# Increments of the tensor engine: drains behind the products of 32 images, and two gate banks in the expert stage

## The chip, the cores and the metric

The kernel runs on one core of one Trainium2 chip. The metric is the device time of one execution in microseconds; the time of the kernel before is the median of three runs. The trace is of one profiled execution. PE is the tensor engine, ACT the scalar engine, DVE the vector engine, POOL the general engine (GpSimd), SP the engine that issues most DMAs.

## The reference, cut to what matters

The input x is 32 images of 64 channels and 48 x 48 = 2304 pixels. Each image goes through a similarity product of all its pixels with one another; its pixels are then the nodes of a graph with 262144 edges and self loops (attention over the edges gives each node a gate), and the two best of four experts are applied to each node.

```python
# for each image, after a layer norm over the channels:
xn = xf / nrm[:, None, :]
s = jax.nn.relu(jnp.einsum('bcp,bcq->bpq', xn, xn)) ** GAMMA      # 2304 x 2304, GAMMA = 2
g = jnp.einsum('oc,bcp->bop', Wc, xf) + bc[None, :, None]
out = jnp.einsum('bpq,bcq->bcp', s, g)                            # added to x
# then over the nodes (after a layer norm): attention over the edges, scores, the best two experts
alpha = ee / (denom[dst] + 1e-16)
agg = jax.ops.segment_sum(h[src] * alpha[:, :, None], dst, num_segments=M)
for ei in range(NUM_EXPERTS):
    g = jnp.where(topk_i == ei, w, 0.0).sum(-1)
    hh = jax.nn.gelu(x @ W1[ei] + b1[ei], approximate=False)
    out = out + g[..., None] * (hh @ W2[ei] + b2[ei])
```

## The kernel before

Every engine has its own program, and they meet at semaphores. An instruction of PE raises one when it is done (`then_inc`), and other engines wait for its count (`wait_ge`; `at_least` is a wait that is left out where the count is not positive). The stages in order of time are these. A sort of the edges fills the span up to 1382 us. Then PE, ACT and DVE work through the 32 images, while POOL gathers rows of finished images for the edges, 128 nodes with each indirect DMA, in eight groups (`gather` L1075, `group` L1089); a group begins once the images that it needs have been written to memory (L1091 to L1093). After the last group come the scans over the edges. The last stage goes through the 32 images again with the experts, and POOL gathers the scans' results (R, L1133) beside it, 18 DMAs for an image.

**An image** is 45 steps (`body`, L1219). The 2304 columns are taken in five chunks (four of 512 columns and one of 256), and the rows in nine pairs of 128 pixels. Step t forms the gram of one pair with one chunk: for each of the two halves a product of the high parts (L1228) and one with the low parts (L1229), four products and four weight loads. The last of them raises `pe_gram`. ACT takes the gram out of its bank with a Relu (rel, L1396), ACT or DVE squares it (L1401, L1584), and `values` (L1198) multiplies the square of step t - 3 (LAG) into the accumulator of its chunk with four matmuls at L1209 (two as the program writes them, each run in two parts); each step's `values` raises `pe_acc`. Two gram banks alternate: the gram of step t waits for rel of step t - 2. The waits of `values` for squares (L1202, L1203) stand behind the gram of the step in PE's program, and everything on PE runs in that order.

Four helpers put the other products of an image between its steps, all in one bank, `misc`: `pre` (L1146, layer norm and values' rows), `turn` (L1160, transposes of the normed pixels, 8, 8 and 2 of them), `post` (L1172) and `tokens` (L1187). Each is called three times for an image, and the last product of a call raises its semaphore. ACT and DVE wait for all of these counts; DVE's `sums` (L1540) takes a finished chunk out of its accumulator, ACT at L1400 and DVE at L1583 wait for `pe_acc` before a slot of squares is written again (five SLOTS).

**The last stage** has 12 steps for an image (`combine` on PE, L1292): three chunks of 2 x 384 columns, four experts each. A step is `up` (the first expert layer, L1301, two banks), Gelu on ACT (hid, L1464), `gb` (the gates spread over the hidden rows, L1309, one bank pair), the product of the two on DVE (hg, L1823, two slots) and `down` (L1276, the second layer, into `eacc`), one step later. `pe_up`, `pe_gb` and `pe_dn` are raised each step. In PE's order step i is: wait for Gelu i - 2, up(i); wait for hg i - 1, gb(i); wait for hg i - 1, down(i - 1).

Of the kernel before, what the change touches and what calls it, by code (L numbers as in the profile page):

```python
# [18 lines left out]
ALU = mybir.AluOpType  # L19
# [547 lines left out]
def flow(nc, n, Wc, bc, Wg, att_s, att_d, b_gat, gamma, beta, W1, b1, W2, b2):  # L567
# [34 lines left out]
    with ExitStack() as ctx, ExitStack() as early, ExitStack() as late:  # L602
# [140 lines left out]
        hg = ph("hg", [HID, 2, 2, EW])  # L743
        res = ph("res", [P, 2, HALF])
        up = [late.enter_context(nc.psum_tensor(f"up{i}", [P, 2, 512], F32)) for i in range(2)]
        gb = late.enter_context(nc.psum_tensor("gb", [P, 2, 512], F32))
# [90 lines left out]
        pe_gb = sem("pe_gb")  # L837
# [299 lines left out]
        def _(pe):  # L1137
# [8 lines left out]
            def pre(b, par, i):  # L1146
# [6 lines left out]
                for s in range(s0, s0 + k):  # L1153
                    for h in range(2):
                        rows = slice(h * C, (h + 1) * C)
                        last = pe.matmul(misc[:, h, (s - s0) * P:(s - s0 + 1) * P], xh[rows, par, s * P:(s + 1) * P], wpre[rows, :],
                                         start=True, stop=True)
                last.then_inc(pe_pre, 1)

            def turn(b, i):  # L1160
# [7 lines left out]
                for q in range(q0, q0 + k):  # L1168
                    last = pe.transpose(bank[:, (q - q0) * P:(q - q0 + 1) * P], tw[:, q, :, :].rearrange("p a c -> p (a c)"), ident16[:, :])
                last.then_inc(pe_tr, 1)  # L1170

            def post(b, par, i):  # L1172
# [7 lines left out]
                for s in range(s0, s0 + k):  # L1180
                    for h in range(2):
                        rows = slice(h * C, (h + 1) * C)
                        last = pe.matmul(misc[:, h, (s - s0) * PW:(s - s0 + 1) * PW], x2[rows, par, s * P:(s + 1) * P], wpost[rows, :],
                                         start=True, stop=True)
                last.then_inc(pe_post, 1)

            def tokens(b, i):  # L1187
# [6 lines left out]
                for s in range(s0, s0 + k):  # L1194
                    last = pe.transpose(misc[:, i % 2, (s - s0) * P:(s - s0 + 1) * P], t2[:, s, :, :].rearrange("p a c -> p (a c)"), n.ident[:, :])
                last.then_inc(pe_tt, 1)

            def values(b, par, u):  # L1198
# [9 lines left out]
                for j in (0, 1):  # L1208
                    last = pe.matmul(acc[(par + c) % 2][j * C:(j + 1) * C, 0:w], gT[:, par, 2 * k + j, :], s2[:, u % SLOTS, j * w:(j + 1) * w],  # L1209
                                     start=k == 0, stop=k == PAIRS - 1)  # L1210
                last.then_inc(pe_acc, 1)
# [7 lines left out]
            def body(b, par, nth, before, more):  # L1219
                pe.wait_ge(l_in[par], 32 * (nth + 1))  # L1220
                for t in range(STEPS):
# [4 lines left out]
                    for j in (0, 1):  # L1226
                        pixels = slice((2 * k + j) * P, (2 * k + j + 1) * P)
                        pe.matmul(bank[:, j, 0:w], hl[:, par, pixels], hl[:, par, o:o + w], start=True, stop=False)  # L1228
                        last = pe.matmul(bank[:, j, 0:w], lh[:, par, pixels], hl[:, par, o:o + w], start=False, stop=True)  # L1229
                    last.then_inc(pe_gram, 1)  # L1230
# [29 lines left out]
            pe.transpose(up[0][0:HID, 0, 0:NX], b1r[:, :], n.ident[0:NX, 0:NX]).then_inc(pe_b, 1)  # L1260
# [15 lines left out]
            def down(b, par, i, opening):  # L1276
# [575 lines left out]
```

## Time and profile before

| what | value |
|---|---|
| median of 3 runs (9693.49 to 9716.93) | 9710.2 us |
| the profiled execution's own time | 9711.95 us |
| its span | 9710.1 us |
| PE busy | 4430.3 us, 46% |
| weight loads of PE | 1419.2 us, 15% |
| DVE busy | 4179.3 us, 43% |
| ACT busy | 2871.0 us, 30% |
| POOL busy | 3400.5 us, 35% |
| granted clock of PE, mean | 0.697 |

Busy time is summed over the span; weight loads overlap products. A matmul's end in the trace is modelled, its start is not. The granted clock is the share of full speed: 1.00 is 2.4 GHz and 0.50 is 1.2 GHz, and a stretch between them held both. An idle time in square brackets stands ahead of an instruction and names what released it; "issue" means nothing that the profile shows, "remote" a signal whose sender it cannot place.

### The profile page before, as it was taken

What the parts mean: (1) busy time and instruction counts of PE and PEld (TensorE: products, weight loads), DVE (VectorE), ACT (ScalarE), POOL (GpSimd) and SP (SyncE); (2) the same over time, 40 slices, a digit from 0 to 9 for tenths busy, and PEclk for the clock granted to TensorE, in tenths of its full rate; (3) what the DMA queues carried; (4) which work ended last, traced back from release to release, by engine and by line L of the source; (5) the groups of instructions that cost most, each with busy time, mean ns of one, the idle gap of its engine ahead of it and who ended that gap; (6) DMA issues with size and microseconds to landing.
All of it is one profiled execution on the core that took longest, in us unless ns stands there. A gap on an engine that the chain in (4) does not pass through costs nothing. (4 is left out here: it accounts for less than half of the span.)

```text
span 9710.1 us, 67440 instructions
## 1 busy us (share of the span) xinstructions
PE 4430.3 (46%) x19408; PEld 1419.2 (15%) x19408; DVE 4179.3 (43%) x4795; ACT 2871.0 (30%) x3766; POOL 3400.5 (35%) x3444
## 2 busy tenths in 40 slices
PE   0011039991111111111179219999991004767778
PEld 0011013320000000000023003333330001111112
DVE  8999965540000000000035105555558963444445
ACT  0000057760000000000057107777771102333333
POOL 2000000007666766667610760000007864333331
PEclk9855569995555555555589559999995555666667
DMA  0000001111111111111111111101013331111111
GB/s 38 0 0 0 17 16 33 29 27 18 19 22 18 20 17 19 26 18 20 17 24 30 25 15 31 30 26 33 25 30 114 122 97 23 44 43 36 44 36 46
DMA packets 287256, 303.47 MB, mean 31 GB/s; under 512 B 178301, under 2 KB 242024, under 8 KB 286184
## 3 DMA queue, kind: packets, MB, share of 16 engines
q1 hardware_dynamic: 145848, 226.51, 7.7%
q0 software_dynamic: 107840, 72.05, 5.6%
q10 hardware_dynamic: 33280, 1.18, 0.2%
q8 instruction: 167, 2.74, 0.1%
q14 instruction: 121, 0.99, 0.0%
HBM read 139.76 MB, written 140.87 MB: 29 GB/s over the span
## 5 line engine op out<-in xcount | busy, mean ns | idle before, releaser
L1080 POOL DMA_INDIRECT rows<-htab_d,cidx x2624 | 2719.0, 1036 | 1063.7 <-issue 885.3
L1584 DVE TENSOR_TENSOR s<-rel 128x1024 f32<-128x1024 f32 (+1 forms) x960 | 1071.1, 1118 | 4194.7 <-issue 2230.9
L1396 ACT ACTIVATE rel<-gram 128x1024 f32<-128x1024 f32 (+1 forms) x1440 | 1344.9, 940 | 3691.1 <-remote 2449.4
L1228 PE MATMUL gram<-hl 128*128 128x512 f16 (+1 forms) x2880 | 1088.5, 383 | 1809.9 <-issue 1439.3
L1209 PE MATMUL acc<-s,gT 128*64 128x512 f32 (+1 forms) x5760 | 1576.4, 610 | 136.6 <-issue 136.5
L1229 PE MATMUL gram<-hl,lh 128*128 128x512 f16 (+1 forms) x2880 | 1078.8, 379 | 0.2 <-issue 0.2
L1093 POOL DMA_INDIRECT adh<-htab_d,heads x8 | 7.7, 965 | 2762.7 <-DMA htab_d<-hx 2761.0
L1823 DVE TENSOR_TENSOR hg<-gb,hid 128x768 f32<-128x768 f32 x384 | 367.5, 957 | 897.8 <-ACT hid L1464 649.3
L1228 PEld LDWEIGHTS gram<-hl 128*128 128x128 f16 x2880 | 289.2, 100 | 2869.6 <-issue 2218.5
L1464 ACT ACTIVATE hid<-up,b1t 128x768 f32<-128x768 f32 x384 | 342.7, 901 | 1111.2 <-PE up L1301 618.5
L1133 POOL DMA_INDIRECT R<-seg_d,nidx x576 | 550.1, 955 | 191.9 <-issue 168.3
L241 PE MATMUL turned<-ident,edges 128*128 128x128 f32 x544 | 99.8, 365 | 1006.5 <-DVEq L358 1006.5
L1301 PE MATMUL up<-tne,w 64*128 64x384 f32 x1536 | 511.7, 755 | 0.6 <-DVEq L1724 0.6
L1309 PE MATMUL gb<-ge,pick 8*128 8x384 f16 x768 | 257.2, 426 | 515.5 <-DVE hg L1823 372.0
L1401 ACT ACTIVATE s<-rel 128x1024 f32<-128x1024 f32 (+1 forms) x480 | 466.4, 972 | 20.1
L1289 PE MATMUL eacc<-hg,w 128*64 128x384 f32 x1536 | 466.1, 697 | 0.8 <-DVE hg L1823 0.8
L1045 POOL MEMSET mean<- 64x64 f32 x1 | 0.1, 145 | 1271.8 <-POOLq L90 1271.8
L308 DVE TENSOR_TENSOR edges<-edges 128x2048 f32<-128x2048 f32 (+1 forms) x204 | 412.0, 2020 | 34.1 <-ACT edges L259 27.0
L1209 PEld LDWEIGHTS acc<-s,gT 128*64 128x64 f32 x5760 | 307.8, 141 | 763.5 <-issue 729.3
L309 DVE TENSOR_TENSOR edges<-edges 128x2048 f32<-128x2048 f32 (+1 forms) x204 | 410.5, 2012 | 0.0
L259 ACT ACTIVATE edges<-turned 128x1024 f32<-128x1024 f32 x68 | 67.7, 1023 | 934.8 <-PE turned L241 934.7
L1229 PEld LDWEIGHTS gram<-hl,lh 128*128 128x128 f16 x2880 | 292.8, 102 | 158.7 <-issue 29.7
(330 smaller groups left out, 3925.0 us busy)
## 6 DMA issues: line engine op xcount, KB each, us to landing
rows<-htab_d,cidx POOLq DMA_INDIRECT x2624
raw_d<-rows POOLq DMA_DIRECT2D x32, 984.0 KB
got<-raw_d SPq DMA_DIRECT2D x32, 984.0 KB
seg_d<-got SPq DMA_DIRECT2D x32, 984.0 KB, 3.9
lh<-hl SPq DMA_DIRECT2D x64, 288.0 KB
x_d<-x SPq DMA_DIRECT2D x32, 576.0 KB
tn_d<-tf SPq DMA_DIRECT2D x32, 576.0 KB
tne<-tn_d SPq DMA_DIRECT2D x32, 576.0 KB
```

The source lines that it names most:

```text
L308: dve.tensor_tensor(lo, a, b, ALU.min)
L309: step(dve.tensor_tensor(hi, a, b, ALU.max))
L1080: pool.indirect_dma_start(out=rows[:, c % 2, j, :], out_offset=None, in_=n.htab, in_offset=bass.IndirectOffsetOnAxis(ap=cidx[:, c % 2, j:j ...
L1133: pool.indirect_dma_start(out=R[:, par, j, :], out_offset=None, in_=n.seg, in_offset=bass.IndirectOffsetOnAxis(ap=nidx[:, par, j:j + 1], a ...
L1209: last = pe.matmul(acc[(par + c) % 2][j * C:(j + 1) * C, 0:w], gT[:, par, 2 * k + j, :], s2[:, u % SLOTS, j * w:(j + 1) * w], start=k == 0 ...
L1228: pe.matmul(bank[:, j, 0:w], hl[:, par, pixels], hl[:, par, o:o + w], start=True, stop=False)
L1229: last = pe.matmul(bank[:, j, 0:w], lh[:, par, pixels], hl[:, par, o:o + w], start=False, stop=True)
L1289: last = pe.matmul(bank[h * C:(h + 1) * C, 0:EW], w2[:, k, :], hg[:, (i + 0) % 2, h, :], start=False, stop=k == NX - 1)
L1301: last = pe.matmul(up[i % 2][:, h, 0:EW], w1[rows_, k, :], tne[rows_, par, cp * EW:(cp + 1) * EW], start=True, stop=True)
L1396: act.activation(rel[:, t % RELS, 0:2 * w].rearrange("p (j x) -> p j x", j=2), gram[(par + t) % 2][:, :, 0:w], ACT.Relu, scale=1.0 / SPLIT ...
L1401: act.activation(s2[:, t % SLOTS, 0:2 * w], rel[:, t % RELS, 0:2 * w], ACT.Square).then_inc(a_s2, 1)
L1584: dve.tensor_tensor(s2[:, t % SLOTS, 0:2 * w], rel[:, t % RELS, 0:2 * w], rel[:, t % RELS, 0:2 * w], ALU.mult).then_inc(v_s2, 1)
```

## The change

In the images, the increment is taken off the last product of gram, pre, turn, post and tokens. A drain of PE is put behind the product, and the drain raises the semaphore. The values raise theirs only at the end of a chunk, by a drain too; the semaphore then counts chunks, `sums` on DVE counts so too, and the waits of ACT and DVE ahead of a slot of squares are removed. In the last stage up has one bank and gb two, hg has three slots, gb comes before up, and down runs two steps behind instead of one. `pe_gb` is gone, `pe_dn` is raised at the end of a chunk, and DVE's product waits for Gelu alone. The waits on PE follow: gb(i) waits for hg i - 2, up(i) for Gelu i - 1. DVE's `sums` of that stage move one step later.

```diff
@@ the banks and slots of the last stage
-        hg = ph("hg", [HID, 2, 2, EW])
+        hg = ph("hg", [HID, 3, 2, EW])
-        up = [late.enter_context(nc.psum_tensor(f"up{i}", [P, 2, 512], F32)) for i in range(2)]
-        gb = late.enter_context(nc.psum_tensor("gb", [P, 2, 512], F32))
+        up = late.enter_context(nc.psum_tensor("up", [P, 2, 512], F32))
+        gb = [late.enter_context(nc.psum_tensor(f"gb{i}", [P, 2, 512], F32)) for i in range(2)]
@@ pre on PE; turn, post and tokens in the same way
-                        last = pe.matmul(misc[:, h, (s - s0) * P:(s - s0 + 1) * P], xh[rows, par, s * P:(s + 1) * P], wpre[rows, :],
+                        pe.matmul(misc[:, h, (s - s0) * P:(s - s0 + 1) * P], xh[rows, par, s * P:(s + 1) * P], wpre[rows, :],
                                          start=True, stop=True)
-                last.then_inc(pe_pre, 1)
+                pe.drain().then_inc(pe_pre, 1)
@@ values on PE
-                last.then_inc(pe_acc, 1)
+                if k == PAIRS - 1:
+                    pe.drain().then_inc(pe_acc, 1)
@@ body on PE
-                        last = pe.matmul(bank[:, j, 0:w], lh[:, par, pixels], hl[:, par, o:o + w], start=False, stop=True)
-                    last.then_inc(pe_gram, 1)
+                        pe.matmul(bank[:, j, 0:w], lh[:, par, pixels], hl[:, par, o:o + w], start=False, stop=True)
+                    pe.drain().then_inc(pe_gram, 1)
@@ down on PE
-                    last = pe.matmul(bank[h * C:(h + 1) * C, 0:EW], w2[:, k, :], hg[:, (i + 0) % 2, h, :], start=False, stop=k == NX - 1)
-                last.then_inc(pe_dn, 1)
+                    last = pe.matmul(bank[h * C:(h + 1) * C, 0:EW], w2[:, k, :], hg[:, i % 3, h, :], start=False, stop=k == NX - 1)
+                if k == NX - 1:
+                    last.then_inc(pe_dn, 1)
@@ combine on PE
+                    if i == 0:
+                        pe.wait_ge(gl_in[par], 96 * (nth + 1))
                     if before or i >= 2:
-                        pe.wait_ge(a_hid, b * ESTEPS + i - 1)
+                        pe.wait_ge(v_hg, b * ESTEPS + i - 1)
+                    for h in (0, 1):
+                        o = h * HALF + cp * EW
+                        pe.matmul(gb[i % 2][:, h, 0:EW], pick[:, k, :], g[0:2 * NX, par, o:o + EW], start=True, stop=True)
+                    if before or i >= 1:
+                        pe.wait_ge(a_hid, b * ESTEPS + i)
                     for h in (0, 1):
                         rows_ = slice(h * C, (h + 1) * C)
-                        last = pe.matmul(up[i % 2][:, h, 0:EW], w1[rows_, k, :], tne[rows_, par, cp * EW:(cp + 1) * EW], start=True, stop=True)
+                        last = pe.matmul(up[:, h, 0:EW], w1[rows_, k, :], tne[rows_, par, cp * EW:(cp + 1) * EW], start=True, stop=True)
                     last.then_inc(pe_up, 1)
-                    if i == 0:
-                        pe.wait_ge(gl_in[par], 96 * (nth + 1))
-                    if before or i >= 1:
-                        pe.wait_ge(v_hg, b * ESTEPS + i)
-                    for h in (0, 1):
-                        o = h * HALF + cp * EW
-                        last = pe.matmul(gb[:, h, 0:EW], pick[:, k, :], g[0:2 * NX, par, o:o + EW], start=True, stop=True)
-                    last.then_inc(pe_gb, 1)
-                    if i:
-                        down(b, par, i - 1, not before)
+                    if i >= 2:
+                        down(b, par, i - 2, not before)
                     elif before:
-                        down(b - 1, 1 - par, ESTEPS - 1, False)
+                        down(b - 1, 1 - par, ESTEPS - 2 + i, False)
             mix(pe, combine)
-            down(B - 1, 1, ESTEPS - 1, False)
+            for i in (ESTEPS - 2, ESTEPS - 1):
+                down(B - 1, 1, i, False)
@@ squares on ACT; on DVE in the same way
                         act.wait_ge(a_rel, STEPS * b + t + 1)
-                        at_least(act, pe_acc, STEPS * b + t - SLOTS + 1)
@@ the product hg on DVE
-                    dve.wait_ge(pe_gb, b * ESTEPS + i + 1)
-                    if before or i >= 2:
-                        dve.wait_ge(pe_dn, b * ESTEPS + i - 1)
-                    dve.tensor_tensor(hg[:, i % 2, :, :], gb[:, :, 0:EW], hid[:, i % 2, :, :], ALU.mult).then_inc(v_hg, 1)
-                    if before and i == 1:
+                    dve.tensor_tensor(hg[:, i % 3, :, :], gb[i % 2][:, :, 0:EW], hid[:, i % 2, :, :], ALU.mult).then_inc(v_hg, 1)
+                    if before and i == 2:
```

## Rows read from the trace of the kernel before

**Rows 1.** Busy time by stage: stretch, length, each engine's busy time (instructions), clock, DMA.

```profile
1382.00:2154.00 772.00, 743.44 (x3794) 242.90 (x3792) 420.73 (x477) 553.55 (x773) 0.00 (x0) 1.00 0.10 27
2154.00:4909.00 2755.00, 436.41 (x1119) 112.29 (x1115) 126.31 (x142) 164.87 (x227) 1911.68 (x2021) 0.52 0.13 19
4909.00:5350.00 441.00, 411.34 (x2098) 135.67 (x2098) 230.32 (x264) 305.30 (x432) 0.19 (x1) 0.97 0.11 29
...
5792.00:7320.00 1528.00, 1440.90 (x7385) 476.36 (x7383) 813.56 (x932) 1067.93 (x1510) 1.21 (x2) 0.98 0.10 29
...
8015.00:9710.00 1695.00, 1187.62 (x4028) 315.43 (x4028) 738.64 (x1440) 523.99 (x575) 560.48 (x607) 0.65 0.18 39
```

**Rows 2.** Waits of the whole run: engine, line, releaser, total, times, longest.

```profile
POOL adh L1093 <- DMA htab_d<-hx: 2761.0, 3, 1527.0
```

**Rows 3.** Timeline of one full-rate step: start, duration, engine, line, operation, idle before.

```profile
6501.90 0.39 PE L1228 MATMUL gram<-hl 128*128 128x512 f16 x1
...
6502.56 0.38 PE L1229 MATMUL gram<-hl,lh 128*128 128x512 f16 x1
...
6502.87 1.08 PE L1209 MATMUL acc<-s,gT 128*64 128x512 f32 x4
6503.05 1.02 ACT L1396 ACTIVATE rel<-gram 128x1024 f32<-128x1024 f32 x1 [0.74 <-PE gram L1229]
...
6503.88 0.39 PE L1228 MATMUL gram<-hl 128*128 128x512 f16 x1
```

**Rows 4.** Busy time by stage, of L1228 alone: PE, weight loads, clock, DMA.

```profile
1382.00:2154.00 772.00, 270.00 (x751) 73.15 (x750) 1.00 0.10 27
2154.00:4909.00 2755.00, 123.16 (x216) 27.32 (x216) 0.52 0.13 19
4909.00:5350.00 441.00, 149.02 (x414) 40.66 (x414) 0.97 0.11 29
...
5792.00:7320.00 1528.00, 519.68 (x1449) 141.63 (x1448) 0.98 0.10 29
```

**Rows 5.** Waits of the stretch 2154 to 4909 us.

```profile
ACT rel L1396 <- remote: 2007.0, 79, 66.2
```

**Rows 6.** Timeline of ACT in a gather stretch, 2450 to 2585 us.

```profile
2461.64 1.02 ACT L1396 ACTIVATE rel<-gram 128x1024 f32<-128x1024 f32 x1 [21.38 <-remote]
...
2528.84 1.02 ACT L1396 ACTIVATE rel<-gram 128x1024 f32<-128x1024 f32 x1 [65.09 <-issue]
...
2551.24 1.02 ACT L1396 ACTIVATE rel<-gram 128x1024 f32<-128x1024 f32 x1 [19.54 <-issue]
2579.29 0.60 ACT L1396 ACTIVATE rel<-gram 128x512 f32<-128x512 f32 x1 [27.03 <-remote]
```

**Rows 7.** Timeline of PE in a gather stretch, inside one turn.

```profile
2424.44 0.22 PE L1169 MATMUL misc<-ident,tw 128*128 128x128 f16 x1 [1.29 <-issue]
2427.24 0.27 PE L1169 MATMUL misc<-ident,tw 128*128 128x128 f16 x1 [2.58 <-issue]
```

**Rows 8.** Waits of the last stage, 8015 to 9710 us.

```profile
ACT hid L1464 <- remote: 462.8, 45, 22.1
...
DVE hg L1823 <- remote: 155.2, 25, 24.3
```

**Rows 9.** Timeline of the last stage: two steps near 9066, then two near 9684.

```profile
9065.96 1.65 PE L1301 MATMUL up<-tne,w 64*128 64x384 f32 x4
...
9069.77 1.65 PE L1301 MATMUL up<-tne,w 64*128 64x384 f32 x4
...
9682.88 0.90 ACT L1464 ACTIVATE hid<-up,b1t 128x768 f32<-128x768 f32 x1 [1.30 <-PE up L1301]
...
9683.99 0.30 PEld L1301 LDWEIGHTS up<-tne,w 64*128 64x128 f32 x4 [0.60 <-ACT hid L1464]
9683.99 0.92 PE L1301 MATMUL up<-tne,w 64*128 64x384 f32 x4
...
9686.05 0.30 PEld L1301 LDWEIGHTS up<-tne,w 64*128 64x128 f32 x4 [0.60 <-ACT hid L1464]
```

More of the change, by code:

```diff
@@ L836, in flow @@
         a_hid = sem("a_hid")
-        pe_gb = sem("pe_gb")
         v_hg = sem("v_hg")
@@ L1168, in turn @@
                 for q in range(q0, q0 + k):
-                    last = pe.transpose(bank[:, (q - q0) * P:(q - q0 + 1) * P], tw[:, q, :, :].rearrange("p a c -> p (a c)"), ident16[:, :])
-                last.then_inc(pe_tr, 1)
+                    pe.transpose(bank[:, (q - q0) * P:(q - q0 + 1) * P], tw[:, q, :, :].rearrange("p a c -> p (a c)"), ident16[:, :])
+                pe.drain().then_inc(pe_tr, 1)
             def post(b, par, i):
@@ L1182, in post @@
                         rows = slice(h * C, (h + 1) * C)
-                        last = pe.matmul(misc[:, h, (s - s0) * PW:(s - s0 + 1) * PW], x2[rows, par, s * P:(s + 1) * P], wpost[rows, :],
+                        pe.matmul(misc[:, h, (s - s0) * PW:(s - s0 + 1) * PW], x2[rows, par, s * P:(s + 1) * P], wpost[rows, :],
                                          start=True, stop=True)
-                last.then_inc(pe_post, 1)
+                pe.drain().then_inc(pe_post, 1)
             def tokens(b, i):
@@ L1194, in tokens @@
                 for s in range(s0, s0 + k):
-                    last = pe.transpose(misc[:, i % 2, (s - s0) * P:(s - s0 + 1) * P], t2[:, s, :, :].rearrange("p a c -> p (a c)"), n.ident[:, :])
-                last.then_inc(pe_tt, 1)
+                    pe.transpose(misc[:, i % 2, (s - s0) * P:(s - s0 + 1) * P], t2[:, s, :, :].rearrange("p a c -> p (a c)"), n.ident[:, :])
+                pe.drain().then_inc(pe_tt, 1)
             def values(b, par, u):
@@ L1208, in values @@
                 for j in (0, 1):
-                    last = pe.matmul(acc[(par + c) % 2][j * C:(j + 1) * C, 0:w], gT[:, par, 2 * k + j, :], s2[:, u % SLOTS, j * w:(j + 1) * w],
+                    pe.matmul(acc[(par + c) % 2][j * C:(j + 1) * C, 0:w], gT[:, par, 2 * k + j, :], s2[:, u % SLOTS, j * w:(j + 1) * w],
                                      start=k == 0, stop=k == PAIRS - 1)
-                last.then_inc(pe_acc, 1)
+                if k == PAIRS - 1:
+                    pe.drain().then_inc(pe_acc, 1)
             pe.wait_ge(x_in[0], 64)
@@ L1259, in _ @@
             pe.wait_ge(ew_in, 160)
-            pe.transpose(up[0][0:HID, 0, 0:NX], b1r[:, :], n.ident[0:NX, 0:NX]).then_inc(pe_b, 1)
+            pe.transpose(up[0:HID, 0, 0:NX], b1r[:, :], n.ident[0:NX, 0:NX]).then_inc(pe_b, 1)
             pe.wait_ge(v_set, 1)
@@ L1463, in combine @@
                         act.wait_ge(v_hg, b * ESTEPS + i - 1)
-                    act.activation(hid[:, i % 2, :, :], up[i % 2][:, :, 0:EW], ACT.Gelu, bias=b1t[:, i % NX:i % NX + 1]).then_inc(a_hid, 1)
+                    act.activation(hid[:, i % 2, :, :], up[:, :, 0:EW], ACT.Gelu, bias=b1t[:, i % NX:i % NX + 1]).then_inc(a_hid, 1)
                     if ahead >= 1:
@@ L1540, in sums @@
             def sums(b, par, nth, c):
-                dve.wait_ge(pe_acc, STEPS * b + PAIRS * (c + 1))
+                dve.wait_ge(pe_acc, NCH * b + c + 1)
                 if c == 0:
@@ L1582, in body @@
                         dve.wait_ge(a_rel, STEPS * b + t + 1)
-                        at_least(dve, pe_acc, STEPS * b + t - SLOTS + 1)
                         dve.tensor_tensor(s2[:, t % SLOTS, 0:2 * w], rel[:, t % RELS, 0:2 * w], rel[:, t % RELS, 0:2 * w], ALU.mult).then_inc(v_s2, 1)
@@ L1609, in _ @@
             dve.wait_ge(pe_b, 1)
-            dve.tensor_copy(b1t[:, :], up[0][0:HID, 0, 0:NX]).then_inc(v_set, 1)
+            dve.tensor_copy(b1t[:, :], up[0:HID, 0, 0:NX]).then_inc(v_set, 1)
             done = [1]
@@ L1807, in sums @@
             def sums(b, par, nth, cp):
-                dve.wait_ge(pe_dn, b * ESTEPS + (cp + 1) * NX)
+                dve.wait_ge(pe_dn, b * ECH + cp + 1)
                 if cp == 0 and (not isinstance(nth, int) or nth):
@@ L1819, in combine @@
                     dve.wait_ge(a_hid, b * ESTEPS + i + 1)
-                    dve.wait_ge(pe_gb, b * ESTEPS + i + 1)
-                    if before or i >= 2:
-                        dve.wait_ge(pe_dn, b * ESTEPS + i - 1)
-                    dve.tensor_tensor(hg[:, i % 2, :, :], gb[:, :, 0:EW], hid[:, i % 2, :, :], ALU.mult).then_inc(v_hg, 1)
-                    if before and i == 1:
+                    dve.tensor_tensor(hg[:, i % 3, :, :], gb[i % 2][:, :, 0:EW], hid[:, i % 2, :, :], ALU.mult).then_inc(v_hg, 1)
+                    if before and i == 2:
                         sums(b - 1, 1 - par, nth - 1 + par, ECH - 1)
-                    if i % NX == 1 and i > 1:
+                    if i % NX == 2 and i > 2:
                         sums(b, par, nth, i // NX - 1)
```

## Prediction, made before the change was run

> **What bounds the kernel now.** I read the busy time by stage first, because the page's shares are a mean over stages with different limits. [rows 1] has three kinds of stretch. In three of them (1382 to 2154, 4909 to 5350, 5792 to 7320) PE is busy 743 of 772, 411 of 441 and 1441 of 1528 us, at a granted clock of 0.97 to 1.00, the upper level (2.4 GHz), and POOL does nothing. Between them POOL gathers: PE is busy 436 of 2755 us at 0.52, near the lower level (1.2 GHz). The last stage has PE busy 1188 of 1695 us at 0.65. Why the fast stretches cannot be hidden stands in the waits of the whole run [rows 2]: POOL's gather of heads waits 2761 us, 3 times, for rows that only finished images write; its longest wait, 1527 us, is the last fast stretch itself. So 772 + 441 + 1528 = 2741 us of image work lie on the path, and there PE sets the pace. [rows 3] has three full columns of that work: a step of 1.98 us (gram starts 6501.90 and 6503.88), four gram products, then four value products (acc) 0.31 us after the last gram's start, then the next gram. ACT waits 0.74 us for PE in that step, not PE for ACT.
>
> The gather stretches need the counts of [rows 4] and the waits of [rows 5]. There 216 gram products, 108 steps, get done in 2755 us, against 1449 in the last fast stretch. ACT's rel waits 2007 us in 79 waits there for something that the profile cannot place, up to 66.2 us. ACT's timeline shows its size [rows 6]: rel comes 67.2 us after the one before when a step and two turns lie between (16 + 32 PE instructions, weight loads counted), 22.4 us for a step alone, 28.05 us for a step and a short turn (16 + 4). All three give 1.40 us for each PE instruction, with or without an increment (a turn of 16 instructions has one). PE's own timeline shows transposes in the middle of one turn that start 2.8 us apart, with no semaphore between them [rows 7]. [rows 1] has POOL's pace: 2755 us for 2021 instructions, 1.36 us each. So one PE instruction gets through per POOL gather: a limit on throughput, not a late signal.
>
> **Drains in the images.** Every image has 45 gram ends, 5 chunk ends of the values and 12 ends of pre, turn, post and tokens: 62 drains, 1984 in all. What they cost counts in the fast stretches. By [rows 4] those hold 751 + 414 + 1449 = 2614 first gram products, two a step: 1307 steps, or 29 images of 45; the other drains there are 17 x 29 = 493.
> The gram drain stands on the path: behind it wait the values of step t-3, already computed, and behind them the next gram. Today the values start 0.31 us after the last gram product starts (6502.56 to 6502.87), before its modelled end at 0.38; the signal reaches ACT 0.49 after that start (rel at 6503.05). After the drain PE has to begin anew. No row shows PE starting after its own end; the nearest is PE after a signal of ACT: hid ends at 9682.88 + 0.90 = 9683.78, up's weights start at 9683.99, so 0.21 us [rows 9]. Ends: least, the modelled end and an instant start, 0.38 - 0.31 = 0.07; most, the signal at 0.49, a start of 0.21, and 0.21 again since the two waits of values now come after the drain and not beside the products: 0.91 - 0.31 = 0.60. A gain is excluded: a PE that has waited for its end starts nothing sooner than one that has not. I take the middle of 0.38 and 0.49, plus 0.21, less 0.31: 0.33 us, since the PE row after ACT is the one that shows this engine starting. 1307 x 0.33 = 431 us.
> For the other 493 I take 0.30 (their products are shorter, and the restart is the same), with the same ends: 148 us.
> Some of it could lie beside waits: PE's idle time for ACT in these stretches is small, as 1441 of 1528 us are busy. Nothing covers it.
>
> In the gather stretches the drain empties PE before the next step may issue. Instructions stay as many, so 1.40 us each stays; at worst each drain misses one turn of POOL's, 1.40 x 62/45 = 1.9 us a step of 22.4, 9 of the 108 steps, which the last fast stretch then does at 2.3 us: 20 us. The other end is nothing; I take 12.
> The page "TensorE: Matmul & The Clock Gate" of the Trainium skill (Part 2, step by step) says that the end of one product overlaps the fill of the next, and its latency formulas put the overlap at about 166 ns at the upper clock; my estimate from that page is 1800 x 0.166 = 300 us lost, by which the sum would be 10,024 us, and it speaks against the change. The trace agrees as far as acc starts ahead of the modelled end of gram.
>
> **Fewer increments and waits.** The chunk semaphore falls from 45 to 5 increments an image and ACT and DVE lose one wait a step. rel(t) already waits for gram(t), which PE issues after values(t-4), so the wait dropped has always been met: nothing. "TensorE: Matmul & The Clock Gate" (Part 3, the cost) gives 26.3 ns for an increment; my estimate, 40 x 32 + 384 + 288 fewer increments, is 51 us gained, by which the sum would be 10,252 us. No run here shows that: at full rate gram and acc follow each other without such a gap.
>
> **The last stage.** PE's instructions are the same; the order becomes gb(i), up(i), down(i-2), with one up bank, two gb banks, three hg slots. At the lower clock the step is 3.81 us (up at 9065.96 and 9069.77) [rows 9], and PE never rests. The new wait is up(i) for Gelu(i-1), and behind it queue up(i) and down(i-2); it has 0.90 + 0.21 us to get through, beside down and gb, 3.81 - 1.65 = 2.2 us of PE work. It is covered. At the upper clock (step 2.06, up at 9683.99 and 9686.05) the cover is 2.06 - 0.92 = 1.14 against 1.11: just covered, and only after the R gathers have ended. What is lost is running ahead: after a stall two Gelus can be ready today, then only one. By [rows 8] ACT's hid waits 45 times for what the profile cannot place, 462.8 us, and DVE's hg 25 times, 155.2. Worst: one Gelu and its start (1.11) after each of 45 stalls, plus a second: 90 us lost. Best: DVE's 155 us go with the gb wait that it loses. But the stall is PE's pace beside R gathers, as above, and up's signal now comes behind gb. I take 0.
>
> **Sum.** The profiled execution took 9711.95 us, 1.85 beyond its span and 1.8 above the median; 9712 + 431 + 148 + 12 + 0 = 10,303, so 10,300 us. With the ends: 9712 + 0.07 x 1800 - 155 = 9683 and 9712 + 0.60 x 1800 + 20 + 90 = 10,902; the terms do not all lie at one end, and 9,850 to 10,800 is this case's range.
>
> **Rivals.** *Drains set the images free of the gather* (the other side, faster). If what is late beside POOL were only the arrival of a product's increment, a drain might signal in time, and images would run beside the gather: the fast stretches of 441 and 1528 us vanish into it, and the first grows by the drains of its 375 steps and 142 others, 375 x 0.33 + 142 x 0.30 = 166 us: 9712 - 441 - 1528 + 166 = 7,909, about 7,900. It decides at whether a drain is through in under 1.4 us per instruction of its step. For it: the releaser that the profile cannot name, 2007 us. Against it: transposes stall with no increment between them, and PE stops issuing. 0.13.
> *The change doesn't do what it says*: increments are as late as before, since a drain waits for the same completions. That is contained in the forecast, which gives the gather nothing back.
> *The restart is free*: PE goes on at the product's end, 0.07 us; 9712 + 0.07 x 1800 = 9,838, or down to no change where the gap of 0.31 already holds the end. 9,700 to 9,850; 0.10, a fifth of it faster, half same, the rest slower.
> *The last stage's unplaced waits were order, not pace*: then 463 + 155 = 618 us go and pay for the drains: 10,303 - 618 = 9,685, from 9,600. Decided by whether hid's 45 waits shrink. 0.04, faster mostly.
> *The clock falls*: the drains rest PE each step, and the fast stretches, now at 0.97 to 1.00, fall to the lower level, where gram and acc products take about twice as long (gb and up of the two clocks, 1.65 against 0.92). All steps: 2741 more, 9712 + 2741 x 0.9 + 590 = 12,800, 0.03; the short steps of each image alone (9 of 45, about 1.1 us more each over 29 images): 290 more, 10,600, 0.05. "TensorE: Matmul & The Clock Gate" (a second failure mode of the gate) tells of a kernel that rests briefly between groups of products and swings between the levels; no fast stretch here shows it yet.
>
> **How the numbers follow.** Forecast 0.65, free restart 0.10, last stage 0.04, short steps 0.05, all steps 0.03, set free 0.13. About 0.3% is what a measurement of this kernel can tell from no change. Faster: 0.13 + 0.04 + 0.02 = 0.19. Same 0.05. Slower: 0.65 + 0.08 + 0.03 = 0.76. The range leaves out "set free", "all steps" and the lower part of "last stage", 0.19 together: 9,680 to 10,800.
>
> **What would show it.** Right: the last fast stretch longer by 0.30 to 0.35 us a step, the step 2.3 us, acc 0.6 to 0.7 us after the last gram's start, PEclk still 0.97 or more; rel still 22.4 us apart beside the gather; the last stage within 60 us of 1695. Wrong: rel a few us apart beside POOL's gather (set free); acc at 0.38 (free restart); gram of 0.6 us in fast stretches (clock); a last stage under 1600 or over 1790 us.

## The result and the profile after

The changed kernel takes 10,213.96 us (median of 8 runs, 10,176.92 to 10,235.99) against 9,709.58 us for the kernel before on the same chip: 1.0524 times, 95% interval 1.0503 to 1.0546. The forecast was 10,300 us, range 9,680 to 10,800. The profiled execution has a span of 10,188.5 us, 478 more than before.

The first view is the busy time by stage, with the stretches cut at the same events as in [rows 1]. The columns are the stretch, its length, the busy time of PE, weight loads, DVE, ACT and POOL with their instructions, the clock, the share of DMA and GB/s.

```profile
1382.00:2316.00 934.00, 783.15 (x3786) 250.91 (x3786) 420.03 (x476) 562.41 (x771) 0.00 (x0) 0.99 0.08 22
2316.00:5074.00 2758.00, 392.29 (x1083) 103.47 (x1083) 126.53 (x142) 164.05 (x227) 1917.17 (x2021) 0.52 0.13 19
5074.00:5615.00 541.00, 440.29 (x2132) 141.90 (x2133) 230.59 (x264) 311.76 (x432) 0.00 (x0) 0.97 0.09 24
...
6059.00:7892.00 1833.00, 1508.22 (x7303) 487.83 (x7303) 805.84 (x919) 1076.08 (x1495) 0.28 (x1) 0.98 0.08 23
...
8588.00:10188.00 1600.00, 1107.76 (x4032) 298.56 (x4032) 740.97 (x1440) 527.48 (x575) 565.23 (x607) 0.70 0.19 41
```

The three fast stretches grew by 162, 100 and 305 us, 567 in all (5792 to 7320 became 6059 to 7892). PE has nearly as many products in them as before (13,221 against 13,277). Its busy time is 136 us longer, of which 1307 x 0.07 = 91 us are the modelled ends of gram that the values used to cover; the rest of the growth is idle time between its products. The clock there is still 0.97 to 0.99, the upper level. The stretch beside the gather is 2758 us against 2755, with 2166 PE instructions and weight loads against 2234. The last stage is 95 us shorter. The waits of the whole run say the same: what [rows 2] had as 2761.0 us is now this.

```profile
POOL adh L1092 <- DMA htab_d<-hx: 3329.5, 3, 1833.0
```

The timeline of two full-rate steps, to be read against [rows 3]:

```profile
6999.52 0.39 PE L1228 MATMUL gram<-hl 128*128 128x512 f16 x1 [0.23 <-issue]
...
7000.17 0.38 PE L1229 MATMUL gram<-hl,lh 128*128 128x512 f16 x1
7000.69 1.02 ACT L1397 ACTIVATE rel<-gram 128x1024 f32<-128x1024 f32 x1 [1.70 <-PEq L1230]
...
7000.87 1.08 PE L1208 MATMUL acc<-s,gT 128*64 128x512 f32 x4 [0.32 <-issue]
...
7001.89 0.39 PE L1228 MATMUL gram<-hl 128*128 128x512 f16 x1
...
7002.54 0.38 PE L1229 MATMUL gram<-hl,lh 128*128 128x512 f16 x1
...
7003.14 1.08 PE L1208 MATMUL acc<-s,gT 128*64 128x512 f32 x4 [0.21 <-DVE s L1583]
```

From the start of the last gram product to the values it was 0.31 us; now it is 0.70 (7000.17 to 7000.87) and 0.60 (7002.54 to 7003.14), and these two forms make up most steps. The step is 2.37 us (6999.52 to 7001.89), where it was 1.98. The signal to ACT hardly moved: 0.52 us after the last product's start, 0.49 before; its sender is now PE's sequencer (PEq), so the drain.

Beside the gather, ACT's timeline answers to [rows 6]:

```profile
2586.36 1.02 ACT L1397 ACTIVATE rel<-gram 128x1024 f32<-128x1024 f32 x1 [21.38 <-PEq L1230]
...
2652.89 1.02 ACT L1397 ACTIVATE rel<-gram 128x1024 f32<-128x1024 f32 x1 [64.42 <-PEq L1230]
...
2676.02 1.02 ACT L1397 ACTIVATE rel<-gram 128x1024 f32<-128x1024 f32 x1 [20.27 <-PEq L1230]
2704.05 0.60 ACT L1397 ACTIVATE rel<-gram 128x512 f32<-128x512 f32 x1 [27.00 <-PEq L1230]
```

The distances are 66.5, 23.1 and 28.0 us, where they were 67.2, 22.4 and 28.05. So no more steps get through there than before. The products themselves are not what is held: the one whose signal releases rel at 2586.36 had started 18.9 us earlier, all four of its gram within 1.3 us.

```profile
2566.20 0.61 PE L1228 MATMUL gram<-hl 128*128 128x512 f16 x1
...
2567.46 0.63 PE L1229 MATMUL gram<-hl,lh 128*128 128x512 f16 x1
```

In the last stage, the waits that answer to [rows 8]:

```profile
ACT hid L1464 <- PE up L1309: 487.0, 254, 3.2
ACT hid L1464 <- remote: 479.2, 49, 24.9
...
PE up L1309 <- ACT hid L1464: 383.4, 70, 24.8
```

DVE's 155.2 us for an unplaced signal are gone (it no longer waits for gb), though its wait for Gelu rose from 649.3 to 709.9 us. ACT's are not gone. PE's wait for hg ahead of gb, 372.0 us in the page of the kernel before, has become a wait for Gelu ahead of up:

```profile
L1309 PE MATMUL gb<-ge,pick 8*128 8x384 f16 x768 | 257.2, 426 | 515.5 <-DVE hg L1823 372.0
```

### The profile page after: what moved, and what is told of

It is laid out like the page before. It is cut to its first block, busy times and chain, and to the rows that moved or that the text cites. A ratio compares the mean times of both kernels' runs of the same rounds, so it can differ in the third digit from the quotient of the medians.

```text
span 10188.5 us, 67616 instructions
## 1 busy us (share of the span) xinstructions
PE 4455.5 (44%) x19408; PEld 1424.5 (14%) x19408; DVE 4183.9 (41%) x4795; ACT 2911.2 (29%) x3766; POOL 3414.1 (34%) x3444
## 4 chain that ended last, share of the span: by engine, by line
issue 45%; PEldq 12%; PE 8%; PEld 7%; another core or an unknown queue 5%; POOL 5%; ACT 3%; DVE 1%; DMA 0%; ACTq 0%; SPq 0%; DVEq 0%; POOLq 0%
PEldq L1230 9%; POOL rows L1079 5%; PE up L1309 3%; PEld acc L1208 3%; PE eacc L1289 3%; PEld gram L1229 2%; PEld gram L1228 1%; PE gb L1304 1%; ACT rel L1397 1%; ACT hid L1464 1%; PEld misc L1182 1%; PEld misc L1155 1%; PEldq L1202 1%; ACT hl L1356 1%
## 5 line engine op out<-in xcount | busy, mean ns | idle before, releaser
L1208 PE MATMUL acc<-s,gT 128*64 128x512 f32 (+1 forms) x5760 | 1536.3, 608 | 2248.6 <-issue 2089.8
L1228 PE MATMUL gram<-hl 128*128 128x512 f16 (+1 forms) x2880 | 1093.1, 384 | 934.0 <-issue 920.5
L1208 PEld LDWEIGHTS acc<-s,gT 128*64 128x64 f32 x5760 | 330.8, 141 | 2915.3 <-issue 2673.8
L1819 DVE TENSOR_TENSOR hg<-gb,hid 128x768 f32<-128x768 f32 x384 | 367.4, 957 | 800.0 <-ACT hid L1464 709.9
L1309 PE MATMUL up<-tne,w 64*128 64x384 f32 x1536 | 472.2, 701 | 420.5 <-ACT hid L1464 383.4
L1228 PEld LDWEIGHTS gram<-hl 128*128 128x128 f16 x2880 | 287.4, 100 | 2030.5 <-issue 1181.8
L1289 PE MATMUL eacc<-hg,w 128*64 128x384 f32 x1536 | 444.6, 668 | 0.6 <-DVE hg L1819 0.6
```

What stands on the lines that cost most here:

```text
L1309: last = pe.matmul(up[:, h, 0:EW], w1[rows_, k, :], tne[rows_, par, cp * EW:(cp + 1) * EW], start=True, stop=True)
```

## The experiments

Each kernel ran beside the kernel before on the same chip; the median of that was 9,636 to 9,657 us there, and ratios are to it.

**1. The drains in the images alone.** Every line of the diff in pre, turn, post, tokens, values, gram and their waits; the last stage of before.

> The drains in the images alone, with the last stage of the kernel before. Theory: the drains cost all that the three fast stretches grew by in the changed kernel, 162 + 100 + 306 us, and some 5 us beside the gather, and the last stage stays at 1695 us: 573 us over the kernel before, about 10,283 us. Rival: the two parts are not independent, and the last stage also gets shorter when only the images have drains (it starts from another state of PE): then about 10,190 us with a last stage near 1600.

1.0573 times, interval 1.0552 to 1.0594: 10,200.91 against 9,639.59 us, 561 us more. The waits for images are 954, 539 and 1835 us, as in the changed kernel to 3 us. The drains cost what the fast stretches grew by.

**2. The new last stage alone.**

> The new last stage alone, with the images of the kernel before. Theory: the last stage takes 1600 us instead of 1695 on its own account, so 9,615 us, with a granted clock of about 0.70 instead of 0.65 in that stage. Rival: the 95 us were a chance of one profiled execution or came from the drains: 9,710 us.

0.9935 times, 0.9914 to 0.9956: 9,584.22 against 9,639.59 us, 55 us less on median. The gain is the stage's own, but less than the 95 us between the two profiles, so it lies between the two expectations.

**3. Fewer increments, no drains.** The cut shows PE's side; the waits of ACT and DVE ahead of a slot go as in the change, and `sums` counts chunks.

```diff
-                last.then_inc(pe_acc, 1)
+                if k == PAIRS - 1:
+                    last.then_inc(pe_acc, 1)
```

> Fewer increments and no drain: the values raise their semaphore at the end of a chunk, by the last product itself, and ACT and DVE lose their waits for it; all else as before. Theory: nothing waited for those increments, 9,710 us within 20. Rival: each increment holds PE for some tens of ns: 40 fewer an image in 29 images on the path would give 30 us back, 9,680 us.

1.0000 times, 0.9987 to 1.0014. Nothing waited for those increments, and one costs nothing that can be seen. "TensorE: Matmul & The Clock Gate" of the Trainium skill (Part 3, the cost) gives 26.3 ns for each increment in the tail of packed products; my estimate from that figure, 40 x 29 = 1160 increments on the path, is 31 us, which would be 0.9968 and lies outside the interval.

The last stage of this run is that of the kernel before, and it took 1611 us at a clock of 0.70, where [rows 1] has 1695 at 0.65: some of the 95 us is that one profile's lower clock, and why it was lower there stays open. From the first R gather to the end, the old stage takes 1605 to 1652 us in the eight other profiles that have it with POOL's R gathers unchanged, and the new one 1563 to 1603 us in three: the 1695 us were unusually long. stage_only took 1563 us at 0.69, so the clock is not what the new order gains by. To see where the gain lies, compare fewer_inc with stage_only in the 27 gaps between 28 bursts of R gathers (each burst taken as 25 us from its first gather). The sums over the gaps in the view of busy time by stretch, first of fewer_inc, then of stage_only:

```profile
sum 671.00, PE 615.88 PEld 161.11 DVE 330.07 ACT 274.75 POOL 12.45; mean PE 22.81 PEld 5.97 DVE 12.22 ACT 10.18 POOL 0.46
```

```profile
sum 630.00, PE 602.83 PEld 162.10 DVE 322.14 ACT 272.21 POOL 13.96; mean PE 22.33 PEld 6.00 DVE 11.93 ACT 10.08 POOL 0.52
```

The gaps are 41 us shorter in sum. PE's idle time in them falls from 671 - 616 = 55 to 630 - 603 = 27 us, its busy time by 13. The bursts are 700 us in both by the way they were cut. So most of the gain is idle time of PE between the bursts, where gb used to wait for the hg of the step before. Whether it is the second gb bank or the two steps of delay of down was not tried.

**4. The drain behind the gram alone.**

> The drain behind the gram alone; all other products keep their own increments, and the last stage is that of before. Theory: 1307 steps in the fast stretches at 0.33 us, 431 us, so 10,141 us, and the 17 other drains of an image make the rest of images_only, some 140 us. Rival: the drains at pre, turn, post and tokens are the dear ones, since several helpers stand behind one another there: gram alone then costs 300 us or less, 10,010 us.

1.0429 times, 1.0407 to 1.0450: 420 us more on median, where 431 was worked out. The rest of images_only, 561 - 420 = 141 us, is that of the other drains.

**5. Two drains behind the gram; 6. a drain without an increment; 7. the waits of the values ahead of the last gram product.** All with gram drains only.

```diff
@@ gram_two
+                    pe.drain()
                     pe.drain().then_inc(pe_gram, 1)
@@ gram_bare, from the kernel before
                     last.then_inc(pe_gram, 1)
+                    pe.drain()
@@ gram_waits_first, from gram_only
+                        if j and t >= LAG:
+                            squares(b, t - LAG)
+                        elif j and before:
+                            squares(b - 1, STEPS + t - LAG)
                         pe.matmul(bank[:, j, 0:w], lh[:, par, pixels], hl[:, par, o:o + w], start=False, stop=True)
                     pe.drain().then_inc(pe_gram, 1)
@@ values: its waits have moved into squares
-                pe.wait_ge(v_s2, by_dve(STEPS) * b + by_dve(u + 1))
-                pe.wait_ge(a_s2, by_act(STEPS) * b + by_act(u + 1))
```

> Two drains one behind the other after each gram, the second with the increment; all else as in gram_only. Theory: what costs is that PE has to wait for its last product's end and to begin anew, which happens once; the second drain finds PE at rest and costs only its own passage, under 0.05 us: 1.043 to 1.050 times the kernel before. Rival: each drain has a price of its own of about 0.33 us, wherever PE stands: 1.086 times.

> The last product of the gram keeps its increment, and a drain without an increment stands behind it; all else as in the kernel before. Theory: the drain itself holds PE, and who raises the semaphore doesn't matter: as gram_only, 1.043 times the kernel before, with the values 0.6 to 0.7 us after the last gram product's start. Rival: the cost is in the later signal to ACT, which comes by PE's sequencer and not from the product: 1.00 times.

> gram_only, but the waits of the values for their squares stand ahead of the last product of the gram and not behind the drain. Theory: the two gaps seen after the drain, 0.59 and 0.70 us after the last gram product's start, differ by what stands between drain and values; with the waits gone from there all steps take 0.5 to 0.59, which is 0.05 to 0.1 us less for 1307 steps, 65 to 130 us: 1.030 to 1.036 times the kernel before. Rival: the waits pass at no cost, and the whole gap is the drain: 1.043 times. A second rival: ahead of the last product the waits split the gram, and cost there what they save: 1.043 or above, with the four gram products no longer 0.215 apart.

Two drains: 1.0583 times, 1.0542 to 1.0624, between the two expectations: the second drain is neither free nor as dear as the first. A drain without an increment: 1.0445, 1.0401 to 1.0489, the same as gram_only: the hold is the drain's, not the signal's. The waits ahead: 1.0186, 1.0145 to 1.0227, better than expected, so more than half of the price of the gram drain lies in the two waits when they stand behind it. The second rival there falls too: the gram products are as close together as in gram_only. The timelines have the parts. One step of gram_bare:

```profile
6501.69 0.38 PE L1229 MATMUL gram<-hl,lh 128*128 128x512 f16 x1
6502.18 1.02 ACT L1397 ACTIVATE rel<-gram 128x1024 f32<-128x1024 f32 x1 [0.91 <-PE gram L1229]
6502.26 1.08 PE L1209 MATMUL acc<-s,gT 128*64 128x512 f32 x4 [0.20 <-issue]
```

One step of gram_waits_first:

```profile
6501.32 0.38 PE L1237 MATMUL gram<-hl,lh 128*128 128x512 f16 x1
6501.78 1.08 PE L1213 MATMUL acc<-s,gT 128*64 128x512 f32 x4
6501.83 1.03 ACT L1405 ACTIVATE rel<-gram 128x1024 f32<-128x1024 f32 x1 [0.76 <-PEq L1238]
```

One step of gram_two:

```profile
6502.43 0.38 PE L1229 MATMUL gram<-hl,lh 128*128 128x512 f16 x1
6503.21 1.08 PE L1209 MATMUL acc<-s,gT 128*64 128x512 f32 x4 [0.40 <-DVE s L1585]
```

From the last gram product's start to the values: 0.31 without a drain, 0.46 with a drain and nothing behind it, 0.57 here and 0.60 or 0.70 above with the waits behind it, 0.78 with a second drain. (Most steps of gram_bare have 0.69 or 0.58, those of gram_only 0.70 or 0.59; the mean over all steps of the fast stretches is 0.29 before, 0.67 in gram_only and 0.75 in gram_two.) So the wait for the end costs 0.15 us, the waits 0.11 to 0.24, another drain 0.08. 1307 x 0.15 = 196 us against a measured 1.86% of 9,657 = 180 us. By the runs the second drain costs 1.0583 - 1.0429 = 1.54%, or 149 us, 0.11 us for each of the 1307 steps. How the two waits share their part was not tried. "TensorE: Matmul & The Clock Gate" of the Trainium skill (Part 2, single matmul latency) gives 166 ns as the constant of one product's latency beyond its columns at the upper clock. The 0.15 us of the drain with nothing behind it agrees with that; the price of the whole gram drain is more than twice as much.

**8. A pause between gathers.** On the kernel before; `paused` is a semaphore of the copy's own.

```diff
                     pool.indirect_dma_start(out=rows[:, c % 2, j, :], ...).then_inc(landed[t % IN_FLIGHT], 16)
+                    if t:
+                        pool.wait_ge(paused, t)
+                    pool.tensor_copy(idle[:, t % 8, :], cidx[:, c % 2, :]).then_inc(paused, 1)
```

> The kernel before with a copy of 82 numbers a partition on POOL, about 0.75 us, between any two gathers of rows, so that they come about 2.0 us apart instead of 1.25 to 1.4. Theory: one PE instruction gets through per gather, whatever lies between them; then rel comes 16 x 2.0 = 32 us apart beside the gather instead of 22.4, and the time grows by some 2624 x 0.75 = 1970 us. Rival: PE is held only while a gather is being made, and the pause is free for it: a few PE instructions per pause, rel 5 to 8 us apart, most images done beside the gather, and the last fast stretch gone; the time grows by 500 to 900 us.

8,315.5 us in one execution, beside 9,656.68: about 14% less, where both expectations had more time than before. The theory falls; the rival was right that most images are done beside the gather, and wrong about the time. POOL's timeline in a stretch of it, and then PE's:

```profile
2402.66 0.26 POOL L1086 COPY idle<-cidx 128x82 int32<-128x82 int32 x1
2403.08 0.97 POOL L1082 DMA_INDIRECT rows<-htab_d,cidx  x1 [0.17 <-issue]
2404.06 0.26 POOL L1086 COPY idle<-cidx 128x82 int32<-128x82 int32 x1
2404.48 0.97 POOL L1082 DMA_INDIRECT rows<-htab_d,cidx  x1 [0.17 <-issue]
```

```profile
2402.54 0.39 PE L1233 MATMUL gram<-hl 128*128 128x512 f16 x1 [3.09 <-ACT rel L1401]
2402.76 0.38 PE L1234 MATMUL gram<-hl,lh 128*128 128x512 f16 x1
...
2404.09 0.39 PE L1233 MATMUL gram<-hl 128*128 128x512 f16 x1
```

The gathers here start 1.40 us apart (2403.08, 2404.48), each of them 0.97 us long, and yet PE runs a step in 1.55 us (2402.54 to 2404.09). Over the whole stretch the gathers are further apart than before, 1.81 us on average against 1.40, but that alone does not explain it. While images run beside them, 570 intervals between two gathers are 1.30 to 1.45 us long, and PE starts 14 instructions in each of them on average; the kernel before has 95 intervals of that length up to 4400 us, with 0.4 each. So it is not one PE instruction for each gather: what lies between two gathers decides. Busy time by stage, from the first gather on:

```profile
2155.00:4450.00 2295.00, 2133.17 (x10836) 701.78 (x10832) 1218.76 (x1382) 1570.47 (x2217) 2072.16 (x2585) 0.98 0.18 42
4450.00:6708.00 2258.00, 8.81 (x44) 5.55 (x44) 584.63 (x793) 68.96 (x68) 1943.93 (x2753) 0.50 0.17 46
6708.00:8313.00 1605.00, 1093.75 (x4028) 296.83 (x4028) 739.13 (x1440) 524.38 (x575) 559.22 (x607) 0.71 0.17 41
```

All images that were left run beside the gather in 2295 us, and POOL waits for images only once (792.8 us). The price is POOL's: a gather with its copy takes (2881.5 + 473.8 + 1084.3) / 2624 = 1.69 us against (2719.0 + 1063.7) / 2624 = 1.44 before.

**9. Drains of POOL behind each gather; 10. an increment and a wait on POOL's sequencer.**

```diff
@@ pool_drains, for rows and for R
+                    pool.drain()
@@ gather_sem, for rows
+                    pool.sem_inc(paused, 1)
+                    pool.wait_ge(paused, t + 1)
```

> The kernel before with a drain of POOL behind every gather of rows and every gather of R, and no copy. What frees PE in gather_pause is open: a new kind of instruction between the gathers, on which POOL's queue comes to rest (theory A), or the time or the semaphore round trip of the copy (theory B). A: the drain does the same; rel then comes at 2 to 4 us beside the gather, the images are done there, the 14 us stalls in the last stage go too, and the time is 7,500 to 8,000 us. B: a drain takes no time worth the name, gathers stay at 1.25 us, rel stays at about 20 us: 9,600 to 9,700 us.

> The kernel before with a semaphore increment and a wait for it between any two gathers of rows, both on POOL's sequencer, with no copy and no drain. If the sequencer's gap between two gathers is what frees PE, images run beside the gather as in gather_pause, 8,000 to 8,400 us; if POOL's engine has to have come to rest, nothing changes: 9,600 to 9,700 us.

13,127.05 us for the drains: neither expectation. The images run at full rate beside the gather as in theory A (all that were left by 4450 us, as in gather_pause), but each gather now has about 2.3 us of idle time ahead of it:

```profile
L1080 POOL DMA_INDIRECT rows<-htab_d,cidx x2624 | 2696.3, 1028 | 5989.5 <-issue 5976.3 <-POOL cidx L1100 13.2
```

5989.5 / 2624 = 2.28 us, against 1063.7 / 2624 = 0.41. POOL alone then sets the time. The sequencer's increment and wait give 9,215.75 us in one execution beside 9,636.35, between the two expectations. From 2154 to 4909 us, all of it beside the gather, PE does 3,296 products where [rows 1] has 1,119, and from 2420 to 2488 us rel comes mostly 4 to 18 us apart; but POOL still waits 1458 us for images at the end. So POOL's engine need not do anything between two gathers for PE to be freed in part, and yet a copy between them frees PE far more. What it is that they share stays open.

**11. The changed kernel with the copies of gather_pause.**

> The changed kernel with the copy of gather_pause. Theory: the drains cost 0.33 us a step only where images are on the path, and with images beside the gather only the first fast stretch is (375 steps, 142 other drains, 162 us); the last stage gives 60 us back. So about 100 us over gather_pause, 8,415 us. Rival: the drains also hold up the images beside the gather so far that the last group waits for them: then 500 us or more over gather_pause, 8,800 us and above.

8,508.69 us in one execution, 193 over gather_pause, about twice the 100 that were expected. The first wait for images is 955.4 us, 163 more than 792.8, as worked out; the gather from there to the last stage took 4,585 us against 4,553, and the last stage 1,603 at a clock of 0.66 against 1,605 at 0.71, so the 55 us of the new order don't show in this one execution. The theory holds on the main point: drains that cost 561 us with images on the path cost 163 to 193 where most images lie beside POOL.

**12. What the runs point to.** The images of before, the last stage of the change, copies between gathers in groups 0 to 3, and small copies between the R gathers.

```diff
@@ gather, over stage_only
+                    if g < 4:
+                        if t:
+                            pool.wait_ge(paused, t)
+                        pool.tensor_copy(idle[:, t % 8, :], cidx[:, c % 2, :]).then_inc(paused, 1)
@@ R, behind each gather
+                        if j:
+                            pool.wait_ge(r_paused, k * TW + j)
+                            pool.sem_inc(passed, 1)
+                        pool.tensor_copy(r_idle[:, j, :], nidx[:, par, :]).then_inc(r_paused, 1)
```

> The last stage of the changed kernel, the images of the kernel before (no drains), the copy on POOL between any two gathers of rows in groups 0 to 3 alone (in gather_pause the images are done in the fourth), and a copy of 18 numbers a partition between any two gathers of R in the last stage. Theory, from the trace of gather_pause: four groups of 595 us up to 4,538, then four at the 458 us that a group takes without copies and without images, some 70 us of scans behind them, 6,440; the last stage takes 1563 us (stage_only) less about 13 us for each of 28 bursts of R gathers in which PE is no longer held, 1,200 to 1,250; together about 7,670 us, 0.80 times the kernel before. Rival 1: in the last stage the hold has another cause, or the copies cost POOL what PE wins; that stage stays at about 1560: 8,000 us. Rival 2: the last four groups are bound by the transfers and scans behind the gathers, not by POOL, and stay at 500 to 590 us each: 250 to 400 us more.

0.8242 times the kernel before, 0.8201 to 0.8283; median 7,963.66 against 9,641.74 us, faster than both kernels and than gather_pause. The ratio leaves out one of its four executions, which took 9,954 us; it has no trace, and why it took so long stays open, so whoever uses this version should time it often. By stage:

```profile
2154.00:4549.00 2395.00, 2132.90 (x10834) 701.89 (x10832) 1315.67 (x1525) 1580.58 (x2228) 2165.09 (x2660) 0.96 0.19 45
4549.00:6512.00 1963.00, 7.16 (x40) 4.94 (x40) 476.24 (x648) 58.37 (x58) 1448.59 (x1366) 0.50 0.17 46
6512.00:7962.00 1450.00, 1127.72 (x4032) 302.66 (x4032) 743.89 (x1440) 526.98 (x575) 705.40 (x1183) 0.70 0.19 46
```

It missed its 7,670 us by 294: 61 in the groups without copies (1963 against 1902), the rest in the last stage, 1450 us where 1,200 to 1,250 were expected. There the copies gave 113 us over stage_only's 1563, a third of what had been hoped for: ACT still waits 277.8 us in 39 waits for what the profile can't place (437.9 in stage_only). Rival 1 is right for the larger part of that stage's time; which of its two reasons holds was not tried.

## Why the prediction was right, and where it was not

The time was 10,214 us where 10,300 was forecast, and the case that came is the one that was given 0.65. Some of its steps were wrong, and two of them made up for one another.

*The fast stretches set the price.* Shown: they grew by 567 us, more than the 478 that the span did, and after_pause, where two of the three are gone, pays 163 there.

*1307 gram drains at 0.33 us, 431.* Measured alone: 420. The size was right, but not the working, and so the closeness is in part luck. The 0.21 us for PE's restart, taken from a start after ACT's signal, was too much: a drain with nothing behind it costs 0.15 us in all, so the values start 0.08 us after the modelled end (0.46 against 0.38). And the waits for squares, put at nothing in the middle and at 0.21 in the upper end only, cost 0.11 to 0.24 a step; gram_waits_first is the proof. By the steps that make up most of the rows, a gram drain costs 0.29 or 0.39 us, on average 0.38, which would be 494 for 1307 and not 431. What takes some of it back is a step that the text denied ("Nothing covers it"): gram's own wait for ACT's rel, 42.3 us in the last fast stretch before, is gone in gram_only, and all of gram's idle time there falls from 58.5 to 22.9 us. The two rows, of before and of gram_only:

```profile
L1228 PE MATMUL gram<-hl 128*128 128x512 f16 (+1 forms) x1449 | 520.1, 364 | 58.5 <-ACT rel L1396 42.3 <-issue 16.3
```

```profile
L1228 PE MATMUL gram<-hl 128*128 128x512 f16 (+1 forms) x1450 | 523.6, 366 | 22.9 <-issue 22.9
```

*The other 493 drains, 148 us.* Measured as a difference: 141. None of them was timed alone, so the 0.30 us for one is a mean that agrees and no more.

*Beside the gather, 12 us.* The two gather stretches are 2758 and 444 us, 5 more than before, with 2166 against 2234 PE instructions in the long one and more in the short one; too little to tell from the 12. That a drain does not let the images run beside the gather held: rel came 23 and 28 us apart. But the reason given, one PE instruction for each gather, "a limit on throughput, not a late signal", failed twice. gather_pause has gathers 1.40 us apart and PE at full rate. And the signal is late, which the trace of the kernel before had shown already:

```profile
2416.84 1.02 ACT L1396 ACTIVATE rel<-gram 128x1024 f32<-128x1024 f32 x1 [19.23 <-remote]
2417.92 0.61 PE L1228 MATMUL gram<-hl 128*128 128x512 f16 x1 [18.66 <-issue]
...
2419.17 0.63 PE L1229 MATMUL gram<-hl,lh 128*128 128x512 f16 x1
```

With two banks, the gram of a step starts as soon as the rel of two steps before is through (2416.84 + 1.02, then 2417.92). Its own rel is therefore the second one after that, at 2461.64 [rows 6]: 42.5 us after the last gram product had started. All 1440 grams and rels are in the trace, and counted off in pairs, the median from that start to rel is 43 us beside the gather and 0.49 us ahead of it. In the changed kernel it is 18 us beside the gather, since PE stands at its drain instead of running ahead; in gather_pause it is 0.49 throughout. So the products start in a bunch, and what is late, at 1.40 us an instruction on average, lies behind their start: in their end, which the trace only models, or in the signal. The rival that was given 0.13 was right that the signal is late and that much lay there (9712 to 7,900 us by its sum), and wrong that a drain of PE would bring it in time; a copy on POOL did.

*Increments and waits removed, 0.* Measured: 1.0000 times.

*The last stage, 0 within -155 and +90.* Measured alone: 55 us faster, and 95 between the profiles. The step that failed is "I take 0": the stage was judged by its bursts of R gathers, where nothing was gained, while PE's rests between the bursts, 28 of the 41 us there, were not looked at ("PE never rests"). Away from the bursts the new wait of up for Gelu was covered at both clocks, as forecast: up starts 3.81 us apart at the lower one and 2.06 at the upper, as in [rows 9].

```profile
9539.68 1.65 PE L1309 MATMUL up<-tne,w 64*128 64x384 f32 x4
...
9543.49 1.65 PE L1309 MATMUL up<-tne,w 64*128 64x384 f32 x4
...
9547.14 0.92 PE L1309 MATMUL up<-tne,w 64*128 64x384 f32 x4
...
9549.20 0.92 PE L1309 MATMUL up<-tne,w 64*128 64x384 f32 x4
```

*The clock* stayed at its upper level in the fast stretches, with a rest in every step.

So the forecast was 86 us too high, of which 55 are the last stage by the runs; the drains (420 + 141 against 431 + 148) make another 18.

## What to carry to other kernels

On the engine that set the pace here, an increment on an instruction cost nothing that could be seen, and a drain cost the lost overlap and everything that used to pass beside the work: count the waits behind it, too, and put them ahead of the last instruction. When one engine crawls beside another's stream, measure from the start of its instruction to the start of what waits for it, to tell late signals from late work. Here a drain on the crawling engine brought no signal in time; changing what the other engine did between its instructions did, so look at what that does to both. A stage's gain should be timed alone, since two profiles differed by 95 us where the runs gave 55.

## What had not been expected

Beside POOL's gathers of rows, signals of PE came a median of 43 us after the start of the product, at a pace of one PE instruction in 1.40 us. They came in time, and PE ran at full rate, when a copy on POOL (0.26 us in the rows above, 0.41 on average) stood between the gathers, also where the gathers were no further apart. That took 14% off the kernel in the one execution of it, and 17.6% with the last stage and its copies; the drains and increments of PE moved nothing there. A drain on POOL leaves 2.28 us idle ahead of each gather, against 0.41 without it, where one on PE costs 0.15 without its waits. A pause for the R gathers, with a copy of 0.20 us, did far less than for the rows; whether a longer copy would do more was not tried.
